# Softmax attention on Trainium2 with q and k as two fp32r parts in four row groups

## The edit

k and q are split in two fp32r parts. Three products of parts make 24 rows, which are stored stacked, with 8 rows of -1 below them. A head's stack lies four times on the partitions, at 0, 32, 64 and 96: the queries are repeated, the keys are four quarters of T. The two matmuls of a raw unit, and successive second scores, use different row groups. The maxima are turned in fp32 in a slot of the raw banks, split in two on GpSimd, and sent to the four groups by eight DMAs. Second scores have three banks in place of two. The partial sums of each head are added by four fp32 matmuls in a raw slot, with no stores to DRAM. Expert weights load into two buffers from the sync engine's queue. The outputs are divided with queries on the partitions and turned at the end.

```diff
-PARTS = 3
+PARTS = 2
...
+        parts = [sb("parts", [P, PARTS, ST], F32R)[:, :, :], qT[:, 0:PARTS, :].bitcast(F32R)]
...
+            sp.wait_ge(ones_made, 1)
+            minus_ones = hidden_parts[:, :, :, :].rearrange("p a b s -> p (a b s)").bitcast(F32)
+            sp.dma_start(scratch["k"][:, STACKED, :, :], minus_ones).then_inc(ones_stored, 16)
+            sp.dma_start(scratch["q"][:, STACKED, :, :], minus_ones[:, 0:ST]).then_inc(ones_stored, 16)
...
                 own.mark(v.tensor_copy(parts[place][:, 0, :], proj[:, place, :]))
-                v.wait_ge(dve, own.n)
-                own.mark(v.tensor_tensor(rest[:, place, :], proj[:, place, :], parts[place][:, 0, :], ALU.subtract))
 
             def split_others(g):
                 place = g // STEPS
                 v.wait_ge(dve, own.n)
-                own.mark(v.tensor_copy(parts[place][:, 1, :], rest[:, place, :]))
-                v.wait_ge(dve, own.n)
-                v.tensor_tensor(parts[place][:, 2, :], rest[:, place, :], parts[place][:, 1, :],
+                v.tensor_tensor(parts[place][:, 1, :], proj[:, place, :], parts[place][:, 0, :],
...
+RG = 32
+GROUPS = P // RG
 UNITS = 2 * NT
-RAWS = 2 * UNITS
-LEAD = TG * RAWS + 12
 VM = 32
 PARTIALS = P // VM
 QUADS = KEY_TILES // PARTIALS
-KEY_SETS = 4
+SETS = 4
 FOUR = 4
-LATE_HEADS = 2
-EARLY_HEADS = H - LATE_HEADS
-EARLY = EARLY_HEADS * KPH
-LAST = 32
-
-TAIL = H * KEY_TILES - LEAD + PARTIALS
-
-TWO_MINUS_ONES = -(1 + 0xBF80 / 2 ** 23)
+PT = 10
+SHIFT_BANKS = 3
+
+K_ROWS, Q_ROWS = (0, 1, 0), (0, 0, 1)
+STACKED = len(K_ROWS)
+RAW_ROWS = STACKED * KPH
+LEAD = UNITS + 6
...
+def raw_slot(h, u):
+
+    turns = max(h - 1, 0) + (1 if h and u >= TURNED_AFTER else 0)
+    sums = max(h - 3, 0) + (1 if h >= 3 and u >= SUMMED_AFTER else 0)
+    return h * UNITS + u + turns + sums
...
+            def load_shift(h):
+
+                sp.wait_ge(rows_ready, h + 1)
+                for g in range(GROUPS):
+                    for i in range(2):
+                        row = g * RG + RAW_ROWS + i
+                        sp.dma_start(qs[row:row + 1, h % SETS, :].rearrange("o (t s) -> o t s", s=P).bitcast(F32),
+                                     top_rows[:, h % 2, i, :].bitcast(F32)).then_inc(shift_ld[h % 2], 16)
...
+            load_stack(0)
+            sp.dma_start(v_in, scratch["v"]).then_inc(v_ld, 16)
+            for h in range(1, SETS):
                 load_stack(h)
-            load_shift(0)
+            load_weights(0)
+            load_expert_constants(sp, a, ec)
+            load_weights(1)
             for h in range(H):
-
-                if h % TG == TG - 1 and h // TG + 1 < GROUPS:
-                    load_shift(h // TG + 1)
-                if h < EARLY_HEADS:
-                    store_output(h)
-                if h + KEY_SETS < H:
-                    load_stack(h + KEY_SETS)
-
-            for i, stored in enumerate(av_stored):
-                sp.wait_ge(stored, 16 * PARTIALS * len(range(i, EARLY_HEADS, 2)))
-            sp.wait_ge(shifted_full, (H - KEY_SETS + 2) * KEY_TILES)
-            sp.dma_start(den, scratch["av"][0:EARLY_HEADS, KPH:VW, :, :].broadcast_to([EARLY_HEADS, KPH, PARTIALS, ST])).then_inc(den_ld, 16)
-            sp.wait_ge(w_split, E * 2 * FOUR)
-            sp.dma_start(num, scratch["av"][0:EARLY_HEADS, 0:KPH, :, :]).then_inc(num_ld, 16)
+                load_shift(h)
+                if h + SETS - 1 < H and h:
+                    load_stack(h + SETS - 1)
+                if h >= 2 and h % 2 == 0 and h // 2 + 1 < E:
+                    load_weights(h // 2 + 1)
...
+            def split_tops(h):
+
+                pool.wait_ge(slot_taken, turn_slot(h) + 1)
+                if h >= 2:
+                    pool.wait_ge(shift_ld[h % 2], h // 2 * SHIFT_LD)
+                high, low = (top_rows[:, h % 2, i, :] for i in range(2))
+                pool.tensor_copy(high, top[:, h % 2, :]).then_inc(rows_high, 1)
+                pool.wait_ge(rows_high, h + 1)
+                pool.tensor_tensor(low, top[:, h % 2, :], high, ALU.subtract).then_inc(rows_ready, 1)
+
+            done = 0
+            for h in range(H):
+                split_tops(h)
+                upto = min(E * FOUR, (h + 1) * E * FOUR // (H - 1))
+                for n in range(done, upto):
+                    split_weights(n)
+                done = upto
...
-            def split_tops(g):
-
-                v.wait_ge(raw_taken, (g + 1) * TG * UNITS)
-                own.mark(v.tensor_tensor(top[:, :], tops[:, :, 0], tops[:, :, 1], ALU.max))
-                for i in range(PARTS):
-                    v.wait_ge(dve, own.n)
-                    if i == PARTS - 1:
-                        v.tensor_copy(top_parts[:, i, :], top[:, :]).then_inc(tops_ready, 1)
-                    else:
-                        if i == 0 and g:
-                            v.wait_ge(tops_turned, g)
-                        own.mark(v.tensor_copy(top_parts[:, i, :], top[:, :]))
-                        v.wait_ge(dve, own.n)
-                        own.mark(v.tensor_tensor(top[:, :], top[:, :], top_parts[:, i, :], ALU.subtract))
...
+            def take_rows(h):
+                n = turn_slot(h)
+                if h >= 2:
+                    v.wait_ge(rows_ready, h - 1)
+                v.wait_ge(slot_full, n + 1)
+                v.tensor_reduce(top[:, h % 2, :], S1[n % 2][0:NT, 0:2 * P].rearrange("t (f s) -> t s f", f=2),
+                                axis=AX.X, op=ALU.max).then_inc(slot_taken, 1)
+
+            def take_sums(h):
+                n = sum_slot(h)
+                v.wait_ge(slot_full, n + 1)
+                v.tensor_copy(sums[:, h, :, :], S1[n % 2][:, 0:NT * VW].rearrange("p (t w) -> p t w", t=NT)).then_inc(slot_taken, 1)
...
+                if r >= PT:
+                    s.wait_ge(av_quad, (r - PT) // PARTIALS + 1)
+                s.activation(pt[:, r % PT, :], S2[r % SHIFT_BANKS][:, :], ACT.Exp, scale=KPH ** -0.5).then_inc(exp_done, 1)
...
+            def raw(h, u):
+
+                tile, half = divmod(u, 2)
+                if u == 0:
+                    pe.wait_ge(stack_ld[h], STACK_LD)
+                into = free_slot(raw_slot(h, u))
+                for part in range(2):
+                    g = 2 * half + part
+                    rows = slice(g * RG, g * RG + RAW_ROWS)
+                    last = pe.matmul(into[:, part * 512:(part + 1) * 512], qs[rows, h % SETS, tile * P:(tile + 1) * P],
+                                     ks[rows, h % SETS, :], start=True, stop=True)
+                last.then_inc(slot_full, 1)
...
+            def turn_tops(h):
+                pe.wait_ge(slot_taken, raw_slot(h, UNITS - 1) + 1)
+                into = free_slot(turn_slot(h))
...
+                for half in range(2):
+                    last = pe.transpose(into[0:NT, half * P:(half + 1) * P], tops[:, h % 2, half, :], ec.ident[:, :])
+                last.then_inc(slot_full, 1)
...
+            def sum_parts(h):
+
+                pe.wait_ge(av_taken, h + 1)
+                into = free_slot(sum_slot(h))
+                if h == 0:
+                    pe.wait_ge(picked, PARTIALS + 1)
+                for t in range(NT):
+                    last = pe.matmul(into[:, t * VW:(t + 1) * VW], av_out[:, h % 2, t * P:(t + 1) * P], pick[:, :],
+                                     start=True, stop=True)
...
-                pe.matmul(score_bank(r), ks[0:ROWS, h % KEY_SETS, c * P:(c + 1) * P], qs[0:ROWS, h, :],
+                i, g = divmod(c, GROUPS)
+                if c == 0:
+                    pe.wait_ge(shift_ld[h % 2], (h // 2 + 1) * SHIFT_LD)
+                if r >= SHIFT_BANKS:
+                    pe.wait_ge(exp_done, r - SHIFT_BANKS + 1)
+                rows = slice(g * RG, g * RG + RAW_ROWS + 2)
+                pe.matmul(S2[r % SHIFT_BANKS][:, :], ks[rows, h % SETS, i * P:(i + 1) * P], qs[rows, h % SETS, :],
                           start=True, stop=True).then_inc(shifted_full, 1)
...
+                    last = pe.matmul(AV[q * VM:q * VM + VW, :], v_all[:, q * (T // GROUPS // P) + quad, h, :],
+                                     pt[:, r % PT, :], start=(quad == 0), stop=(quad == QUADS - 1))
...
             for k in range(H * QUADS):
 
                 at = k * PARTIALS
-                shifted(at)
-                raw_and_turn(at + LEAD)
-                shifted(at + 1)
-                raw_and_turn(at + 1 + LEAD)
-                raw_and_turn(at + 2 + LEAD)
                 shifted(at + 2)
-                raw_and_turn(at + 3 + LEAD)
+                ahead(LEAD + 2 * k)
                 shifted(at + 3)
-                if k == 1:
-                    pe.wait_ge(av_clear, 1)
-                    pe.wait_ge(v_set, 2)
                 if k:
                     weigh(k - 1)
-
-
-            def sum_last(i):
-                h = EARLY_HEADS + i
-                if i == 0:
-                    pe.wait_ge(pick_ready, 1)
-                    pe.wait_ge(raw_taken, H * UNITS)
```

(278 more changed lines are left out.)

108 lines of the change are left out of this document (34 added, 74 removed).

## What the kernel has to compute

```python
# linear attention layer, then this layer; T = 2048, D = 256, H = 16, KPH = 8
Q = (hs @ q_w + q_b).reshape(B, S, H, HD).transpose(0, 2, 1, 3)
K = (hs @ k_w + k_b).reshape(B, S, H, KPH).transpose(0, 2, 1, 3)
V = (hs @ v_w + v_b).reshape(B, S, H, KPH).transpose(0, 2, 1, 3)
scores = jnp.einsum('bhsk,bhtk->bhst', Q[..., :KPH], K) / math.sqrt(KPH)
attn = jax.nn.softmax(scores, axis=-1)
ao = jnp.einsum('bhst,bhtv->bhsv', attn, V)
mla_out = concat(ao, zeros) @ o_w + o_b
# ... router over mla_out, top 2 of 8 experts, expert MLPs, residual, layer norm
```

## Baseline

| what | us |
| --- | --- |
| time, median of 3 runs (lowest to highest) | 898.3 (896.91 to 899.9) |
| profiled execution, span of the slowest core | 895.1 |
| TensorE busy in the span | 805.5 |
| VectorE busy | 541.8 |
| ScalarE busy | 357.6 |
| GpSimd busy | 151.6 |
| TensorE busy, 600 to 640 us (softmax attention) | 34.31 of 40 |
| VectorE busy, 600 to 640 us | 32.31 of 40 |

### Profiler output for the unedited kernel

One profiled execution on the slowest core, in us unless ns is written; L12 is line 12 of the kernel. 1 busy time (PEld: TensorE's weight loads), 2 busy tenths in 40 slices (PEclk: granted clock), 3 DMA queues, 4 the chain that ended last, 5 costly groups with the idle time before them and its releaser, 6 DMA issues. The chain is left out here.

```text
span 895.1 us, 13450 instructions; the slowest of 8 cores (881.5 to 895.1 us)
## 1 busy us (share of the span) xinstructions
PE 805.5 (90%) x5316; PEld 567.8 (63%) x5316; DVE 541.8 (61%) x1040; ACT 357.6 (40%) x604; POOL 151.6 (17%) x177
## 2 busy tenths in 40 slices
PE   0899999999999999999998946887987999899896
PEld 0688878888888889898897931221221222278796
DVE  3743565554565454645435559878877888365456
ACT  1542153512275222634222220666665777632121
POOL 2541020000010000100001016356473000100001
PEclk9999999999999999999999975899989999979998
DMA  7420000000020000100000015532423010300000
GB/s 200 102 72 1 1 31 18 1 1 1 13 66 1 1 1 1 36 19 1 1 1 1 30 47 120 69 115 70 132 68 87 25 40 22 85 1 1 1 1 24
DMA packets 20507, 33.79 MB, mean 38 GB/s; under 512 B 7884, under 2 KB 13668, under 8 KB 20092
## 3 DMA queue, kind: packets, MB, share of 16 engines
q0 software_dynamic: 4672, 16.44, 6.8%
q1 hardware_dynamic: 14108, 16.42, 6.7%
q10 hardware_dynamic: 1664, 0.07, 0.2%
HBM read 28.30 MB, written 4.57 MB: 37 GB/s over the span
## 5 line engine op out<-in xcount | busy, mean ns | idle before, releaser
L1245 DVE TENSOR_REDUCE tops<-raw 128x1 f32<-128x1024 f32 x128 | 150.8, 1218 | 32.6 <-PE raw L1350 32.5
L1332 ACT ACTIVATE pt<-shifted 128x512 f32<-128x512 f32 x244 | 134.9, 598 | 85.2 <-PE shifted L1378 84.5
L1350 PE MATMUL raw<-ks,qs 96*128 96x512 bf16 x256 | 95.6, 423 | 13.9 <-DMA ks<-k_parts 11.2
L1378 PE MATMUL shifted<-qs,ks 96*128 96x512 bf16 x244 | 97.1, 403 | 5.1 <-DMA qs<-top_rows 4.1
L1378 PEld LDWEIGHTS shifted<-qs,ks 96*128 96x128 bf16 x244 | 23.8, 100 | 105.4 <-ACT pt L1332 72.0
L841 PE MATMUL num_den<-vt,work 128*128 128x65 f32 x512 | 71.1, 262 | 0.0
L1389 PE MATMUL av<-pt,v_all 128*9 128x512 f32 x512 | 70.4, 622 | 0.1
L841 PEld LDWEIGHTS num_den<-vt,work 128*128 128x128 f32 x512 | 67.3, 192 | 0.0
L731 PE MATMUL upd<-wo,work 128*128 128x256 f32 x256 | 58.0, 379 | 0.8 <-ACT work L655 0.8
L838 PE MATMUL num_den<-state,qT 128*128 128x130 f32 x256 | 55.4, 298 | 1.0 <-ACT work L674 1.0
L392 DVE TENSOR_TENSOR work<-kq,causal 128x512 f32<-128x512 f32 x64 | 41.1, 684 | 20.9 <-PE kq L802 20.9
(11 more groups left out here) (221 smaller groups left out, 1432.6 us busy)
## 6 DMA issues: line engine op xcount, KB each, us to landing
w_in<-in_L_ffn_w POOLq DMA_DIRECT2D x16, 512.0 KB, 5.0
ks<-k_parts SPq DMA_DIRECT2D x16, 288.0 KB
x<-in_x POOLq DMA_DIRECT2D x4, 512.0 KB, 4.5
x<-in_L_attn_Wf POOLq DMA_DIRECT2D x4, 512.0 KB, 4.3
x_norm<-in_x POOLq DMA_DIRECT2D x3, 512.0 KB, 5.2
k_parts<-parts SPq DMA_DIRECT2D x12, 128.0 KB, 2.3
qs<-q_parts SPq DMA_DIRECT2D x16, 72.0 KB
kT<-in_L_attn_Wk SPq DMA_DIRECT2D x1, 1024.0 KB, 10.1
```

Source lines behind the costliest of these rows:

```text
L1245: v.tensor_reduce(tops[:, tile % (TG * NT), half:half + 1], S1[half][:, :], axis=AX.X, op=ALU.max)\
L1332: s.activation(pt[:, r % (2 * PARTIALS), :], score_bank(r), ACT.Exp, scale=KPH ** -0.5).then_inc(exp_done, 1)
L1350: last = pe.matmul(S1[unit % 2][:, part * 512:(part + 1) * 512], qs[0:ROWS, h, tile * P:(tile + 1) * P], ks[0:ROWS, h % KEY_SETS, quarter ...
L1378: pe.matmul(score_bank(r), ks[0:ROWS, h % KEY_SETS, c * P:(c + 1) * P], qs[0:ROWS, h, :], start=True, stop=True).then_inc(shifted_full, 1)
```

## On the chip

The kernel now needs 12.4% more time.

The changed kernel takes 1009.3 us (median) against 897.6 us measured beside it: 1.1237 times as long, 95% interval 1.1186 to 1.1289. The ratio leaves out one run of 1026.1 us, in which two cores of one die were granted a lower clock than the other six. The spans of the profiled executions are 895.1 and 1004.7 us.

The account below looks back on a forecast made before the run. The prediction saw no engine full in softmax attention and put a head at TensorE's about 10.5 us plus 2 us of waiting, 12.3 us against 13.7; 16 x 1.4 = 22 us gained gave 876 us, range 850 to 906.

Parts of the forecast that it names:

- The step that failed: Softmax attention, TensorE: 32 raw matmuls 0.21 us apart and four quads at 1.04 us, 11 us, about 10.5 after the overlap.
- The sum: Softmax attention, per head: TensorE about 10.5 us, VectorE 9.9, ScalarE 9.2, with 2 us of waiting: 12.3 us against 13.7.
- 2 us of waiting: Softmax attention, each head: what is left of TensorE's stop for the maxima and of VectorE running dry, 2 us.
- What the overlap saves: TensorE in softmax attention: two row groups running at once save about 1.7 us a head, partly taken back by fp32 turns and sums.
- The way of the maxima: Path added on each head: GpSimd splits the maxima, eight DMAs carry them, about 3.3 us to issue besides landing.
- The seam: Between the stages: two casts or subtractions fewer pay for the larger stores, with no net time counted.
- The way to the other side: Softmax attention: queued DMAs stop TensorE 4 us or more a head, its clock falls, 14.2 us a head, 906 us; slower 0.22.

## Review

### Why the prediction was wrong

The forecast was 876 us, faster, and the kernel took 1009.3 us, slower by 12%.

**The main cause: TensorE's clock.** The raw and the second scores are contracted over 24 and 26 rows of the array where they had 96, and with that TensorE was granted 0.50 of its clock, 1.2 GHz, almost all through softmax attention. It is shown from both sides. With 32 rows in the kernel before, and none of the change's other parts, the clock fell to 0.50 and the time rose from 897.5 to 1019.2 us. In the changed kernel without overlap, 128 rows gave a clock of 0.84 and 1001.9 us, 24 and 26 rows 0.50 and 1091.9 us: 90 us, although with 128 rows TensorE stood longer for the maxima.

**The step that failed.** The sum put TensorE at about 10.5 us a head. It took the costs (0.21 us from one score matmul to the next, 1.04 us for a quad of weighted values) from rows at a clock of 0.96 and carried them over to matmuls of another shape, without asking whether the clock would stay. At 0.50 a quad took 1.90 us, TensorE was busy 36.5 of 40 us, which is 17.0 us of a head, and a head took 18.6 us against 13.4 before: 83.8 of the 109.6 us by which the span grew. The Trainium skill, "TensorE: Matmul & The Clock Gate", section "What's actually happening", says that the clock follows how busy TensorE has been; by the busy share of the profile this trace does not agree, for TensorE was busy 36.5 of 40 us at 0.50 and 34.3 at 0.96.

**Smaller slips of the sum.** Its own terms, 10.5 us of TensorE and 2 us of waiting, make 12.5 us a head and not 12.3, and a head before took 13.4 us and not the 13.7 that it counted. Both are a few us in all and change nothing. VectorE and ScalarE, at 9.9 and 9.2 us a head, were sized well (maxima 1.20 us each, the turned one 0.40), but they set nothing: VectorE waited 148 us for raw scores.

**What the overlap saves.** The prediction put it at 1.7 us a head, with two row groups at once. It was 5.2 us at half the clock: with all scores in one row group a head took 23.8 us, with four groups 18.6. Four matmuls run at once, not two: they started within 0.01 us. The narrow rows lost as much by the clock as the overlap gained, 5.2 us a head between 128 rows and 24 or 26 without overlap. The Trainium skill, "TensorE: Matmul & The Clock Gate", section "Measured speedup vs the span model", gives 3.07 times for four row groups. No run here measured that factor by itself.

**The way of the maxima.** The eight DMAs that carry a head's maxima took 4.96 us to issue, not 3.3. The prediction left 2 us of that on each head. With TensorE's wait for them taken away a head gained only 0.7 us, because slow matmuls hid most of it: TensorE stood 10.2 us for the maxima of 14 heads, 0.7 us each. With 128 rows, at a clock of 0.84, it stood 33.1 us for as many, 2.4 us each, near the estimate.

**The seam.** The prediction let fewer casts between the stages pay for the larger stores, so nothing was to be lost there; it was 23.7 us. The raw scores started 4.6 us later. The first maxima were ready at 559.1 us, and their DMAs were issued from 572.2 on, behind stacks, weights and constants in the same queue; without the wait for them the first second score came 20.7 us sooner.

**The way to the other side.** As the strongest way to a slower kernel the prediction named a wait of 4 us or more for the DMAs on every head, with the clock falling meanwhile, at 906 us. The order of causes was wrong: with no wait for the DMAs at all the clock stayed at 0.50, and the time was 978.5 us.

Had clock and stops both been as hoped, the change would still not have been faster as far as the runs show: 96 rows with no wait for the DMAs took 914.7 us, though without the overlap.

### What to carry to other kernels

A matmul's time from the profile is known for the clock and the shape that it was seen at. Before contracting over fewer rows to gain row groups, run the old kernel with its rows cut: that is a small edit, and here it showed a loss of 122 us where the whole change lost 112. Read the granted clock beside the busy share: TensorE was busy 36.5 of 40 us after the change and 34.3 before, and only the clock told the two apart. Look at what stands ahead of a small DMA on the critical path: here eight of them were issued 13 us after their data was ready. Another queue or another order of issue was not tried.

### What the runs showed of the hardware

- With the same share of busy time the granted clock differed by the rows of the contraction: 0.50 with 24 to 32 rows and 36.5 to 40 of 40 us busy, with four matmuls of different row groups at once or without; 1.00 with 96 rows and 37.9 busy. What in the narrow matmuls it answers to is open: a 128-row matmul ahead of each second score left it at 0.50.
- The clock was low beside waits too. In the kernel before, with 96 rows, it was 0.50 from 540 to 560 us, where TensorE waited for VectorE between raw units and was busy 15.1 of 20 us. In the changed kernel with 128 rows it was 1.00 from 650 to 655 us and 0.60 from 655 to 660 us, after TensorE had stood 2.2 us for maxima.
- At half the clock a matmul started 0.72 us after the last where the rows changed between 128 and one row group, and 0.43 us after it where they did not. The Trainium skill, "TensorEngine Tiling (Array Packing)", section "Key Properties", says that a change of tiling mode drains TensorE; the run agrees.
- Eight DMAs of 2 KB each took 4.96 us to issue, and 7.01 us at the first head, behind bulk loads in the same queue.
